# Two residual loads and the low parts of the second feed-forward weights moved in a transformer block on one core

### Which function is being tuned?

```python
mod = (silu(c) @ wmod).reshape(8, 6, 1, 256)
sa, ca, ga, sb, cb, gb = (mod[:, i] for i in range(6))   # ga, gb: magnitude at least 0.25
h = layernorm(x) * (1 + ca) + sa
a = layer_norm(h) ; q, k, v = a @ Wq, a @ Wk, a @ Wv     # 16 heads of 16
s = q @ k.T / 4, masked to 0 <= i - j <= 128
h = h + (softmax(s) @ v) @ Wo
h = h + gelu(layer_norm(h) @ W1) @ W2                     # 256 -> 1024 -> 256
x = x + ga * h                                            # the residual
g = layernorm(x) * (1 + cb) + sb
out = x + gb * mix(g)                                     # mix: sigmoid(r) * (relu(k)^2 @ Wv)
```

### What was edited?

On VectorE `setup_w2()` stands in front of `scale_x(3)` and no longer behind `setup_s2()`. On SyncE's queue `load_residual(0)` and `load_residual(1)` stand on either side of `fold_den(1)`, and no longer on either side of `save_den(0)`.

```diff
@@ VectorE's order
             maxima(4, 2)
             maxima(4, 3)
+            setup_w2()
             scale_x(3)
             low_f(0, 1, 2)
             divide(2)
@@
             stats_h(3)
             scale_c(2)
             setup_s2()
-            setup_w2()
             low_qk(5)
             low_b(1)
@@ SyncE's order
             stacks(1, 2, 4)
             stacks(2, 0, 2)
             fold_den(0)
-            load_residual(0)
             save_den(0)
-            load_residual(1)
             spread_den(0)
             stacks(2, 2, 4)
             load_mod_a(3)
+            load_residual(0)
             fold_den(1)
+            load_residual(1)
             load_v(1)
             save_den(1)
             load_mod_g(0)
```

### What does the profiler show before the change?

How to read it: one execution, slowest core, us unless ns; L and a number is a source line. 1 busy time by engine, 2 the same in 40 slices (tenths; PEclk the granted TensorE clock), 3 DMA queues, 4 the chain that set the end, 5 groups by cost and what they waited for, 6 DMA issues and landing times.

```text
span 617.7 us, 16387 instructions
## 1 busy us (share of the span) xinstructions
PE 557.5 (90%) x6448; PEld 435.1 (70%) x6448; DVE 417.0 (68%) x830; ACT 446.1 (72%) x749; POOL 379.6 (61%) x610
## 2 busy tenths in 40 slices
PE   8798987897898999999899989899999989999996
PEld 5467764666776776677667766677667768877785
DVE  4786766794656968786967777758766484465453
ACT  2616676797868786887879686978697798956642
POOL 4377427858947357676776579565738477953330
PEclk9999989999999999999999999999999999999999
DMA  5555445423233035322334152323522234111111
GB/s 173 215 158 126 115 111 143 111 54 80 74 82 99 21 89 131 97 68 81 100 89 118 42 139 88 97 84 81 128 53 64 59 76 122 53 31 36 44 43 35
DMA packets 46363, 55.72 MB, mean 90 GB/s; under 512 B 11643, under 2 KB 33469, under 8 KB 46286
## 3 DMA queue, kind: packets, MB, share of 16 engines
q1 hardware_dynamic: 44454, 53.81, 32.0%
q10 hardware_dynamic: 1832, 0.87, 0.6%
HBM read 22.31 MB, written 4.49 MB: 43 GB/s over the span
## 4 chain that ended last, share of the span: by engine, by line
PE 53%; DVE 19%; ACT 11%; POOL 6%; issue 5%; DMA 4%; ACTq 0%; SPq 0%; DVEq 0%; POOLq 0%
DVE nmax L1853 5%; PE rest L361 4%; PE quad L398 4%; PE rest L486 3%; PE rest L447 3%; PE rest L474 3%; PE rest L449 3%; PE rest L448 3%; PE quad L342 3%; PE rest L498 3%; PE rest L239 2%; PE quad L307 2%; DMA rb<-den_rows 2%; DVE hid_lo L1914 2%; DVE quad L1850 2%
## 5 line engine op out<-in xcount | busy, mean ns | idle before, releaser
L2588 POOL TENSOR_SCALAR_AFFINE_SELECT p<-p 128x448 f32<-128x448 f32 x64 | 39.0, 609 | 86.3 <-ACT p L1151 61.6
L1853 DVE TENSOR_REDUCE nmax<-quad 128x8 f32<-128x1032 f32 x64 | 78.9, 1233 | 2.2
L430 PE MATMUL rest<-bt_hi,w_hi 128*128 128x256 f16 x256 | 70.2, 274 | 5.1 <-DVE hid_lo L1914 3.5
L1151 ACT ACTIVATE p<-quad,scale_s 128x576 f32<-128x576 f32 (+1 forms) x73 | 58.9, 822 | 20.7 <-PE quad L342 20.3
L1202 ACT ACTIVATE rest<-rest,bias,scale_g 128x256 f32<-128x256 f32 x128 | 62.8, 532 | 12.7 <-PE rest L432 12.2
L447 PE MATMUL rest<-w_hi,hid_hi 128*128 128x256 f16 x256 | 69.9, 273 | 1.7 <-DVE hid_lo L1914 1.7
L432 PE MATMUL rest<-bt_hi,w_lo 128*128 128x256 f16 x256 | 69.8, 273 | 0.0
L431 PE MATMUL rest<-bt_lo,w_hi 128*128 128x256 f16 x256 | 69.8, 273 | 0.0
L449 PE MATMUL rest<-w_hi,hid_lo 128*128 128x256 f16 x256 | 69.8, 273 | 0.0
L448 PE MATMUL rest<-w_lo,hid_hi 128*128 128x256 f16 x256 | 69.8, 272 | 0.0
L1914 DVE SCALAR_TENSOR_TENSOR hid_lo<-rest,inv_f,hid_hi 128x512 f16<-128x512 f32 x64 | 46.4, 740 | 28.8 <-ACT hid_hi L1212 28.6
(11 more groups left out here) (239 smaller groups left out, 1539.4 us busy)
## 6 DMA issues: line engine op xcount, KB each, us to landing
k_st<-k_two SPq DMA_DIRECT2D x64, 128.0 KB, 2.5
v_blk<-vn SPq DMA_DIRECT2D x16, 512.0 KB, 6.0
q_st<-q_two SPq DMA_DIRECT2D x64, 64.0 KB, 2.1
k_st<-k_two SPq DMA_DIRECT2D x64, 64.0 KB, 2.0
x<-x SPq DMA_DIRECT2D x16, 256.0 KB, 2.8
rb<-den_rows SPq DMA_DIRECT2D x16, 256.0 KB
out<-x SPq DMA_DIRECT2D x16, 256.0 KB, 2.2
xa<-x SPq DMA_DIRECT2D x7, 512.0 KB, 4.2
```

Source lines behind the costliest of these rows:

```text
L430: e.matmul(dst, w1_hi[:, k, ms], bt_hi[:, k, :], start=(k == 0), stop=False)
L1151: e.activation(p32[gp % SLOTS][:, c0:c0 + 2 * w].rearrange("p (n c) -> p n c", n=2), (rest if gp < APART else quad)[:, b0 % HQ:b0 % HQ + 2 ...
L1853: e.tensor_reduce(nmax[:, :, :, qt].rearrange("p a j -> p j a"), quad[:, :, 2 * QB - 2:2 * WIN].rearrange("p j (c a) -> p j a c", a=2), AX ...
```

### How long did it take before?

| | us |
|---|---|
| median of 3 runs | 621.81 (619.74 to 624.12) |
| the profiled execution, its own time | 619.39 |
| span of the profiled execution | 617.7 |
| PE (TensorE matmul) busy | 557.5 (90%) |
| ACT (ScalarE) busy | 446.1 (72%) |
| DVE (VectorE) busy | 417.0 (68%) |
| POOL (GpSimd) busy | 379.6 (61%) |

### Faster or slower?

Change in run time: -0.33%.

| | before | after |
|---|---|---|
| median of 22 runs, us | 621.53 (618.88 to 627.35) | 619.49 (616.74 to 621.15) |
| ratio of the times, 95% interval | | 0.9967 (0.9955 to 0.998) |
| span of the profiled execution, us | 617.7 | 617.3 |
| granted TensorE clock, share of full speed | 0.997 | 0.990 |

The kernel is 0.33% faster, about 2.0 us. The two profiled executions differ by only 0.4 us: the first one of before was a quick draw (its own time was 619.39 us), so the two traces serve to see what moved and not to add up the 2 us. One execution in the second series of before, at 627.85 us, counts as slow and is left out of every comparison.

A forecast was written before the change was run, and what follows sets the result against it. TensorE was taken as the longest-running engine, waiting for others at both places. The sum was 621.8 - 1.0 (at most; about half should survive) + 0.1 = about 621.4 us, 80% range 617.8 to 624.0.

The forecast's parts named there:

- The loads: Around 80 to 90 us: with both residual loads later, the first denominators' broadcast lands earlier, worth at most 1.0 us.
- The move of the subtractions: `setup_w2` from 136.22 us to before `scale_x(3)` at 127.38 us: net 0, perhaps some tenths lost.
- slack that swallows VectorE's delays: Before the denominators at 144.09 us, TensorE's 2.1 us hold by GpSimd's sums absorbs the roughly 1 us bank delay.
- The 2.70 us that the prediction took for the subtractions: On VectorE, the two subtractions take 2.70 us together and delay everything between new and old place by 2.7 us.
- `scale_c(2)`: On VectorE, behind the delayed reciprocal and broadcast: moves from 135.19 to about 137.9 us.
- the transposes: On TensorE: the delayed `low_f(0, 1, 2)` frees their bank about 1 us late.
- the queries' low parts: On VectorE: `low_qk(5)` is reached at about the same time as before, since the subtractions' old place is empty.
- the way in which it could have ended slower: Delayed transposes and `scale_c(2)` hold back scores and exponentials for GpSimd's batch 2 sums: up to 2.7 us added, 624.0 us.

The follow-up runs named there:

- the repeat: Against the kernel with only the subtractions moved, the two subtractions also run a second time at their old place; ratio to before 0.998 (0.9947 to 1.0014).

### Why the direction was right and the size and the place were not

The main cause of the measured 2.0 us is the move of the subtractions, not that of the loads: with the subtractions alone moved the kernel took 0.9959 of the time before (0.9933 to 0.9986), with the loads alone 0.9994 (0.9963 to 1.0026), although these intervals leave room for a small share of the loads. About half of the gain is left when only executions at a high granted clock are compared, and GpSimd's hold-up, which the move removes, accounts for 0.4 to 0.9 us of it in the traces; the other half comes with a clock that was low in fewer executions, by a chain that is not shown. At their old place the two subtractions (both inputs in SBUF) ran against GpSimd's selects while GpSimd was the last to finish before the softmax denominators of unit 3: a select of 0.24 us took 1.22 us and one of 0.54 us took 1.54 us, and TensorE waited 1.0 us for the last select and 2.1 us for the last sum. The last two sums in turn lost 0.8 us to the making of the keys' low parts (`k_two`) on VectorE. Moved in front of the scaling of batch 3, they run where GpSimd is idle (it idles 7.6 us up to 131 us); the keys' low parts come after the sums, and both waits are gone.

- *The loads were forecast to bring up to 1.0 us, 0.5 us in the sum, by an earlier broadcast.* The traces show 0.2 us, no more than their scatter. The transfer and the broadcast did overlap, but from its issue to its use the broadcast took 4.41 us with the loads moved (mean of three traces) against 4.60 us (five traces). The overlap was seen, its price was assumed.
- *The move of the subtractions was forecast to bring 0, with some tenths lost perhaps.* This is the step that failed: it brought the gain. TensorE's 2.1 us wait for GpSimd's sums was read as slack that swallows VectorE's delays, with GpSimd's own end taken as fixed. But a wait for GpSimd names the engine to look at next, and its timeline held two selects at five and nearly three times their usual length, under the very subtractions that were to move. The 2.70 us that the prediction took for the subtractions were stretched too: moved, they took 2.47 us. Without them, in the kernel with the subtractions alone moved, the time from GpSimd's first select of group 13 to its last sum of group 15 fell from 13.04 to 11.71 us, and the kernel's step from VectorE's last maxima of unit 4 to its first of unit 5 from 21.72 to 20.82 us. With the subtractions put a second time at their old place they rose to 13.85 and 22.55 us, with two maxima there, which read one tensor in SBUF, they stayed at 11.71 and 20.79 us.
- *What was to be delayed was delayed.* `scale_c(2)` was forecast at about 137.9 us and stood at 138.58 us in a trace that ran 0.77 us late; the transposes were forecast to wait about 1 us for their bank and waited 1.3 us. VectorE was forecast to reach the queries' low parts at about the same time as before, and did; but ScalarE's high part was not there yet, so it idled 2.6 us and started them 2.6 us later than before (0.77 us of lag taken off). GpSimd also idled 1.8 us for a late exponential, which is the way in which it could have ended slower. These delays did reach TensorE: with the subtractions alone moved its 3.1 us of waits for GpSimd were replaced by 2.5 us of waits for VectorE, which is why so little was left.
- *The size.* 0.4 us forecast, 2.0 us measured. At the place of the move the traces account for 0.9 us with the subtractions alone moved and for 0.4 us with both moved. The other part comes with the clock, for which the forecast had no term: of 69 executions of the kernel before 24 had a mean granted clock of 0.988 or below and 13 took more than 623 us; of 58 with the subtractions moved and nothing with two SBUF inputs left at the old place these were 5 and none. Among executions at 0.990 or more the mean times were 620.2 and 619.0 us. One place is known where the kernel before can lose by it: in one of three traces with the 2.1 us wait the granted clock was at its lower level right behind it, and twelve filler matmuls took 2.92 us and not 1.60 us, a loss of 1.42 us in the step. Where the other executions lose it, and by what chain the move of the subtractions keeps the clock up, stays open: with the subtractions put a second time at their old place GpSimd was held up again, and yet none of 12 executions took more than 622.12 us. That the measured time fell so near the forecast is in part luck: the term that had the sign right, the loads, brought next to nothing, and the one put at nothing brought the gain.

On the cause, the Trainium skill, page "SBUF — State Buffer", section "Who interferes with whom", states that a VectorE instruction with two SBUF inputs contends with a GpSimd instruction that reads SBUF, and that `tensor_reduce` never contends on trn2. The traces agree on both: with the subtractions put a second time at their old place GpSimd's sums of 0.86 and 1.01 us took 1.73 and 1.98 us, and with two maxima of 128x1024 in their stead they took 0.86 and 1.01 us. Of VectorE's 2-port modes the same section states that whoever issues first gets the shared ports for the whole instruction and the other fully blocks. That these subtractions follow it too is not shown, but it fits: the select that began at 136.61 us, under the first subtraction (started at 136.22 us, 1.50 us long), ended at 137.83 us, 0.1 us behind it.

### What carries over to other kernels?

When the last wait in a stage is for GpSimd, compare the lengths of its instructions with those of the same line elsewhere: one that takes several times its usual time may be held up by what VectorE runs at that moment. Here it was VectorE's work with two inputs in SBUF, and moving it to where GpSimd is idle paid, although it delayed other work by as much. An overlap of two transfers is no price by itself. And before differences of half a per cent are read from a pair of traces, take a second trace of the kernel before: two of this one differed by 2.1 us. Compare the granted clocks of all executions as well: a change can pay by making the low ones rarer, which a single pair of traces does not show.

### What did the runs show of the hardware that was not expected?

- The hold-up is mutual and large: the two subtractions took 2.47 us with GpSimd idle, 2.70 us against its selects, and 3.74 us against its sums; the pair that makes the keys' low parts (`k_two`, also two inputs in SBUF) took 1.47 to 1.49 us alone and 2.39 to 2.41 us against the sums in the three traces with the subtractions at their old place.
- TensorE's clock dipped in every trace between 78 and 114 us, at places that changed between the kernels. With the loads in their old place the two windows were 78 to 90 us and 102 to 114 us in three traces (before for the second time, the subtractions alone moved, and with the repeat), 90 to 102 us and 102 to 114 us in the one with the maxima, and the first trace of before had 78 to 90 us alone; with both parts moved they were 78 to 90 us and 90 to 102 us; each of these at a mean of 0.86. With the loads alone moved it was 0.76 over 90 to 102 us and 0.96 over 102 to 114 us.
